# Delta-rule attention and a mixture of experts in one kernel: when the state, the normed rows and the next group's products are computed

## The chip, the core and the metric

One core of one Trainium2 chip. The metric is the device time of one execution in microseconds. Below, TensorE (PE) multiplies, ScalarE (ACT) and VectorE (DVE) read its results from PSUM, GpSimd (POOL) works from SBUF, and SyncE (SP) issues most DMAs.

## The reference

Eight sequences of 512 rows of 128 numbers go through two layers, each with a normalisation ahead of it and a residual sum behind it. The first is a gated delta rule over chunks (the recurrence runs over time), the second a top-p mixture of 8 experts with 512 hidden units.

```python
def step(S, inp):                       # attention, chunk by chunk
    A_i, vsc_i, wkd_i, rkd_i, intra_i, wkp_i, ced_i = inp
    v_new = A_i @ vsc_i - A_i @ wkd_i @ S
    o_i = rkd_i @ S + intra_i @ v_new
    S = ced_i[..., None, None] * S + wkp_i @ v_new
    return (S, o_i)
...
x = x + _L0_attn_ref(_layernorm(x, axis=-1), ...)
probs = jax.nn.softmax(xn @ Wr + br, axis=-1)          # xn = layernorm of x
gate = probs * keep                                    # top-p, sorted cumulative sum below 0.8
h = jax.nn.relu(jnp.einsum('bth,ehf->betf', xn, W1) + b1)
y = jnp.einsum('betf,efh->beth', h, W2) + b2
return x + jnp.einsum('bte,beth->bth', gate, y)
```

## The kernel before

The work is cut into 8 groups (n, h): n is one of four blocks of 128 rows (the recurrence runs over n), h one of two halves of four sequences. After a prologue (constants, keys of all blocks, weight scaling, attention of group 0) there are eight slots, one for each group's experts. Slot g computes the experts of group g, the *back* of group g+1's attention (what needs the state S), and the *front* of group g+3's (what does not need it). Slot 0 has two fronts, groups 2 and 3; slots 5 and 6 have no front, slot 7 has neither.

A slot has 32 units, one for each quarter (c) of each expert's (e) hidden units. In unit u TensorE makes the up product (L1573, three matmuls of 512 columns in fp16, as weights and rows are split in a high and a low part), and the down product (L1558, 12 matmuls of 128) of unit u-5, one of four tiles of an expert. ScalarE reads the up product twice with relu: as fp32 (hf, L670) and as the fp16 high part (hp, L674). VectorE makes the low part by subtraction (the *split*, L1189), and adds the down product of unit u-9, times its gates, to x (the *gather*, L1168). TensorE's up product of unit u waits for ScalarE's hp of unit u-2; ScalarE's hf of unit u for VectorE's split of unit u-2; the down product of an expert's first tile for the split of that expert's last quarter and for the gathers of the expert two before it.

The order on each engine is written out by hand. In unit u an engine does, after the up product's part: the gather or down product, then what the tables `BACK`, `FRONT` give for u, then (VectorE) the split, then the stages that `ROUTER_AT` (of the slot's own group) and `PREP_AT` (of the next group) give. `BACK_FIRST`, `FRONT_FIRST`, `FRONT_SECOND`, `PREP_FIRST` and `ROUTER_FIRST` hold for slot 0. The steps:

- front: gq (products of keys, L1356), d (decays, L1365; ScalarE's exponential dec, L586), v (L1375; ScalarE scales it to V, L570), lt and intra (VectorE's masked products, L902 and L909).
- back: ws and q (products with S), x0, t5, c5, va, lv, vn (a triangular solve; ScalarE scales vn to vnew, L570), o (output, which VectorE adds to x as x1, L984), sn (VectorE updates S with it, L973, at `s`).
- stages 0 to 4: statistics and normed rows xn (L1048 to L1075, into the tile rk); 5: TensorE's transposes (L1529) and ScalarE's high part of xp (L652); 6: VectorE's low part (L1080); 7: the router's product (L1535); 8 to 21: logits, softmax, top-p, gates; 27 and 28: the gates in three bf16 parts (gx, L1137 to L1144); 22, 24 and 26: gates turned (L1542, L658), times the second bias (L1548), added to x (L1149).

The attention steps share three PSUM banks (`ATT`). lt's result goes to HBM by four DMAs and comes back spread over partitions; GpSimd solves 32x32 blocks there (L489, L491) in the next slot, and SyncE brings the inverse back for x0 of the slot after. SyncE's queue, in order: store of a finished group, rows for a later one, the solve's return, lt's copies.

Slot 0 has more to do on ScalarE and VectorE: the high (`high_1`, `high_2`) and low parts (`split_low`) of the expert weights from expert 2 on, and the decays and betas of blocks 1 to 3. The first up product waits for xp's low part.

Of the kernel before, what the change touches and what calls it, by code (L numbers as in the profile page):

```python
# [23 lines left out]
P = 128  # L24
# [27 lines left out]
def preln_layer(nc, x_in, W_write, W_read, W_alpha, W_beta, A_log, dt_bias, Wr, br, W1, b1, W2, b2, out):  # L52
# [13 lines left out]
    with ctx:  # L66
# [50 lines left out]
        wdiag = sb("wdiag", [8, 8])  # L117

# [124 lines left out]
        def place(n, h):  # L243
# [17 lines left out]
        PREP_AT = {14: (0,), 16: (1,), 17: (2,), 18: (3,), 19: (4,), 21: (5,), 23: (6,), 24: (7,), 25: (8,), 26: (9,), 27: (10,)}  # L261
        PREP_FIRST = {22: (0,), 23: (1,), 24: (2,), 25: (3,), 26: (4,), 27: (5,), 29: (6,), 30: (7,), 31: (8, 9, 10)}


        ROUTER_AT = {0: (11, 12), 1: (13,), 2: (14,), 3: (15,), 4: (16,), 5: (17,), 6: (18, 19), 7: (20, 21), 8: (27,), 9: (28,),
                     10: (22,), 11: (24,), 12: (26,)}
        ROUTER_FIRST = {0: (7, 8), 1: (9, 10, 11), 2: (12, 13), 3: (14, 15), 4: (16, 17), 5: (18, 19), 6: (20, 21), 9: (27,),
                        10: (28,), 12: (22,), 14: (24,), 16: (26,)}
# [8 lines left out]
        FRONT = dict(gq=16, d=18, v=22, lt=21, intra=27)  # L277
        FRONT_FIRST = dict(gq=8, d=9, v=10, lt=10, intra=10)
        FRONT_SECOND = dict(gq=25, d=27, v=29, lt=30, intra=31)
        BACK = dict(ws=0, q=1, x0=0, t5=2, c5=4, va=6, lv=8, vn=10, o=12, sn=13, s=15)  # L280
        BACK_FIRST = dict(ws=None, q=None, x0=11, t5=13, c5=15, va=17, lv=18, vn=20, o=21, sn=22, s=23)
# [227 lines left out]
        def _(act):  # L509
# [151 lines left out]
            def slot(moe, back, front, rows, before):  # L661
                n, h = moe
                for u in range(UNITS):
                    e, c = divmod(u, FB)

                    act.wait_ge(m["up_ps"], done(n, h, UNITS, u))
                    act.wait_ge(m["hlo"], done(n, h, UNITS, u))
                    if before is None and u < 2:
                        act.wait_ge(w1_lo, u + 1)
                    act.activation(hf[u % 2], bank[UP[u % 2]][:, :], ACT.Relu, bias=b1s[:, e, c:c + 1],  # L670
                                   scale=H_SCALE).then_inc(m["hf"], 1)
                    if c == 0:
# [46 lines left out]
            pieces(0, 1, 2, 3, 4, 5)  # L719
# [4 lines left out]
            pieces(6)  # L724
            keep_rkT(2, 0)
            pieces(7)
            att_xt(0, 0, ATT_FIRST[0])
            keep_rkT(2, 1)
# [12 lines left out]
            high_2(1)  # L741
# [7 lines left out]
        def _(dve):  # L749
# [227 lines left out]
            def att_x1(n, h, bk, first=False):  # L977
# [6 lines left out]
                dve.tensor_tensor(xg(n, h), tl(bk[2]), xg(n, h), ALU.add).then_inc(att[h]["x1"], 1)  # L984
# [20 lines left out]
            def back_at(u, at, n, h):  # L1005
# [11 lines left out]
                if u == at["o"]:  # L1017
                    att_x1(n, h, ATT, first=at["ws"] is None)
                if u == at["s"]:
                    att_s(n, h, ATT[0])  # L1020
# [215 lines left out]
            def between(k, part):  # L1236
# [9 lines left out]
                if (k, part) == (3, 0):  # L1246
                    norms(1, 2)
                if (k, part) == (4, 1):
                    lengths(1)
                if (k, part) == (5, 0):  # L1250
                    read_keys(2, 0)
                if (k, part) == (5, 1):
                    read_keys(2, 1)
                    weight_bounds()
                if (k, part) == (6, 0):
                    weight_tops()
                    read_keys(3, 0)
# [37 lines left out]
            for q in range(UNITS - GATHER_LAG, UNITS):  # L1295
# [3 lines left out]
        def _(pe):  # L1299
# [194 lines left out]
            def back_at(u, at, n, h, ahead):  # L1494
# [56 lines left out]
            def down(group, e, i):  # L1551
                n, h = group
                if i == 0:
                    pe.wait_ge(m["hlo"], 2 + done(n, h, UNITS, e * FB + FB - 1))
                    pe.wait_ge(m["acc"], done(n, h, E, e))
                for c in range(FB):
                    for j, (a, w) in enumerate(((0, 0), (0, 1), (1, 0))):
                        ins = pe.matmul(dn(n, h, e, i), hp[e % 2][:, a, c, i * P:(i + 1) * P],  # L1558
                                        w2p[:, w, e, c, :], start=(c == 0 and j == 0),
                                        stop=(c == FB - 1 and j == 2))  # L1560
                if i == TILES - 1:
# [65 lines left out]
            def between(k, part):  # L1627
# [5 lines left out]
                if (k, part) == (4, 1):  # L1633
                    turn_rk(1, 1)
                if (k, part) == (5, 0):
                    alpha_beta(1, 0)
                if (k, part) == (5, 1):
                    turn_rk(2, 0)
                    alpha_beta(1, 1)
                if (k, part) == (6, 0):  # L1640
                    weight_tops()
                if (k, part) == (6, 1):
                    turn_rk(2, 1)
                    alpha_beta(2, 0)
                    weight_spread()
# [26 lines left out]
            for q in range(UNITS - DOWN_LAG, UNITS):  # L1672
                down((N - 1, 1), *divmod(q, TILES))

# [22 lines left out]
```

## Time and profile before

| | us |
|---|---|
| median of 3 runs | 547.75 (547.16 to 550.16) |
| the profiled execution | 547.81 |
| its span, first to last instruction | 546.0 |
| prologue, to the first up product | 71.46 |
| slot 0 | 65.53 |
| slots 1 to 4 | 61.02, 60.71, 61.03, 60.68 |
| slots 5, 6, 7 with the end | 57.14, 56.38, 52.05 |

A slot is counted here from its first up product to that of the next. Busy shares over the span: PE 91%, DVE 80%, ACT 77%, POOL 37%. Where an engine stands idle, the profile names what released it; a wait for several things is put down to the last.

### The profile page before, as it was taken

To read this page: it belongs to the slowest core of one execution; us is meant where nothing else is said; L and a number is where in the kernel's file an instruction comes from. 1 tells how busy PE (TensorE), PEld (TensorE's weight loads), DVE (VectorE), ACT (ScalarE), POOL (GpSimd) and SP (SyncE) were. 2 spreads that over 40 slices of the span, in tenths; PEclk is the share of its full clock that TensorE was granted. 3 is DMA by queue.
4 is the path that set the end of the run, shared out by engine and by line. 5 is a ranking of instruction groups with operands and counts; after the bars stand their busy time and mean duration, and the time that the engine had idled before them with its cause. 6 is when DMAs were issued, how large, how long until landed. Compare 5 with 4: busy or idle time off the path is not lost. (4 is left out here: it accounts for less than half of the span.)

```text
span 546.0 us, 13573 instructions
## 1 busy us (share of the span) xinstructions
PE 495.0 (91%) x5031; PEld 380.0 (70%) x5031; DVE 438.3 (80%) x1234; ACT 421.8 (77%) x775; POOL 203.6 (37%) x496
## 2 busy tenths in 40 slices
PE   8978969998999799988999799888997999889997
PEld 7967826776777577756876677666875687666675
DVE  5888778988988689786888689777989686878776
ACT  2565679877886789778887789778887888879994
POOL 7008620486088305870088205860188101000000
PEclk9799979999999999999999999999999999999999
DMA  7932100100200010002000100002000000000000
GB/s 207 271 88 79 46 23 4 43 20 7 50 21 20 17 40 20 22 7 49 2 20 20 36 20 20 21 7 50 2 21 1 11 2 20 1 2 2 20 3 20
DMA packets 32734, 18.26 MB, mean 33 GB/s; under 512 B 9884, under 2 KB 30748, under 8 KB 32668
## 3 DMA queue, kind: packets, MB, share of 16 engines
q1 hardware_dynamic: 32224, 17.19, 11.8%
q8 instruction: 40, 0.66, 0.5%
q10 hardware_dynamic: 444, 0.20, 0.1%
q14 instruction: 26, 0.21, 0.1%
HBM read 12.27 MB, written 5.12 MB: 32 GB/s over the span
## 5 line engine op out<-in xcount | busy, mean ns | idle before, releaser
L1558 PEld LDWEIGHTS bank<-w2p,hp 128*128 128x128 f16 x3072 | 190.6, 98 | 87.0 <-issue 19.8
L1189 DVE TENSOR_TENSOR hp<-w1f,hp 128x512 f16<-128x512 f32 x256 | 179.3, 700 | 70.1 <-ACT hp L674 67.9
L1558 PE MATMUL bank<-w2p,hp 128*128 128x128 f16 x3072 | 212.7, 219 | 20.6 <-DVE x_all L1168 20.4
L670 ACT ACTIVATE w1f<-bank,b1s 128x512 f32<-128x512 f32 x256 | 176.5, 690 | 57.0 <-PE bank L1573 44.7
L1573 PE MATMUL bank<-xp,w1p 128*128 128x512 f16 x768 | 209.5, 382 | 4.5 <-ACT hp L674 4.2
L674 ACT ACTIVATE hp<-bank,b1s 128x512 f16<-128x512 f32 x256 | 175.6, 686 | 0.0
L1573 PEld LDWEIGHTS bank<-xp,w1p 128*128 128x128 f16 x768 | 66.9, 98 | 42.4 <-ACT hp L674 6.0
L491 POOL TENSOR_TENSOR Yb<-Yb,Yt 128x120 f32<-128x120 f32 (+14 forms) x210 | 90.0, 429 | 16.5
L1168 DVE SCALAR_TENSOR_TENSOR x_all<-bank,gates,x_all 128x128 f32<-128x128 f32 x256 | 87.6, 343 | 2.4 <-PE bank L1558 0.6
L489 POOL TENSOR_TENSOR Yt<-Zb,Yb 128x120 f32<-128x120 f32 (+14 forms) x210 | 74.9, 357 | 16.5
L463 POOL TENSOR_TENSOR x_all<-Qs,x_all 128x512 f32<-128x512 f32 x6 | 8.5, 1416 | 150.9 <-ACT x_all L540 150.9
L1328 PE MATMUL bank<-ident 128*128 128x128 f32 x144 | 21.1, 306 | 1.6 <-POOL ident L403 1.6
L489 POOL TENSOR_TENSOR Yt<-Zb,unit 128x128 f32<-128x128 f32 x7 | 3.3, 478 | 49.0 <-DMA Zb<-lt_blocks 49.0
L1328 PEld LDWEIGHTS bank<-ident 128*128 128x128 f32 x144 | 19.8, 219 | 1.6 <-POOL ident L403 1.6
L540 ACT ACTIVATE x_all<-x_all,sc_nmr,sc_one 128x128 f32<-128x128 f32 x32 | 15.7, 499 | 0.0
L652 ACT ACTIVATE xp<-bank 128x512 f16<-128x512 f32 x8 | 4.8, 598 | 13.9 <-PE bank L1529 13.9
L570 ACT ACTIVATE V<-bank,sc_nrm 128x128 f32<-128x128 f32 x32 | 9.1, 369 | 4.5 <-PE bank L1375 4.4
L570 ACT ACTIVATE vnew<-bank,sc_beta 128x128 f32<-128x128 f32 x32 | 9.1, 369 | 2.1 <-PE bank L1463 2.1
L447 POOL TENSOR_TENSOR ldU<-upto,sc_ld 128x512 f32<-128x512 f32 x7 | 7.4, 1059 | 8.9 <-DVE ldU L1224 8.9
L535 ACT ACTIVATE rkT_all<-bank 128x512 f32<-128x512 f32 (+1 forms) x8 | 3.9, 491 | 8.7 <-PE bank L1306 8.7
L984 DVE TENSOR_TENSOR x_all<-bank,x_all 128x512 f32<-128x512 f32 x8 | 5.5, 692 | 6.3 <-PE bank L1470 6.3
L1375 PE MATMUL bank<-Wc,wkx 128*128 128x128 f32 x64 | 8.9, 282 | 1.8 <-ACT Qs L586 1.7
(232 smaller groups left out, 568.6 us busy)
## 6 DMA issues: line engine op xcount, KB each, us to landing
Zb<-lt_blocks SPq DMA_DIRECT2D x7, 512.0 KB, 4.5
x_all<-in_L_attn_out_dram SPq DMA_DIRECT2D x4, 512.0 KB, 5.7
w1f<-in_L_ffn_W_dram SPq DMA_DIRECT2D x1, 2048.0 KB, 10.7
w2f<-in_L_ffn_W_dram SPq DMA_DIRECT2D x8, 256.0 KB, 7.4
rk_rows<-rk SPq DMA_DIRECT2D x8, 256.0 KB, 2.5
out_dram<-x_all SPq DMA_DIRECT2D x7, 256.0 KB, 2.3
wkt<-rk_rows SPq DMA_DIRECT2D x6, 256.0 KB, 2.8
lt_blocks<-LT SPq DMA_DIRECT2D x28, 16.0 KB, 1.5
```

The source lines that it names most:

```text
L489: slink(pool.tensor_tensor(Yt[:, :, lo:W], Zb[:, j, lo:W].unsqueeze(1).to_broadcast([P, COLS, W - lo]), y[:, :, j:j + 1].to_broadcast([P, ...
L491: slink(pool.tensor_tensor(Yb[:, :, lo:W], y[:, :, lo:W], Yt[:, :, lo:W], ALU.subtract))
L540: act.activation(xg(n, h)[:, i, :], xg(n, h)[:, i, :], ACT.Identity, scale=col(sc["one"], n, h, i), bias=col(sc["nmr"], n, h, i)).then_inc ...
L570: ins = act.activation(dst[h][:, i, :], src[:, i, :], ACT.Copy, scale=col(sc[name], n, h, i))
L670: act.activation(hf[u % 2], bank[UP[u % 2]][:, :], ACT.Relu, bias=b1s[:, e, c:c + 1], scale=H_SCALE).then_inc(m["hf"], 1)
L674: act.activation(hp[e % 2][:, 0, c, :], bank[UP[u % 2]][:, :], ACT.Relu, bias=b1s[:, e, c:c + 1], scale=H_SCALE).then_inc(m["hhi"], 1)
L1168: ins = dve.scalar_tensor_tensor(xg(n, h)[:, i, :], dn(n, h, e, i), gates[h][:, i, e:e + 1], xg(n, h)[:, i, :], ALU.mult, ALU.add)
L1189: dve.tensor_tensor(hp[e % 2][:, 1, c, :], hf[u % 2], hp[e % 2][:, 0, c, :], ALU.subtract).then_inc(m["hlo"], 1)
L1328: pe.matmul(bank[b][:, 3 * P:4 * P], ident[:, :], ident[:, :], start=True, stop=True)
L1375: ins = pe.matmul(tl(bk[0])[:, i, :], wkx[h][:, i, 1:P + 1], Wc[:, :], start=True, stop=True)
L1558: ins = pe.matmul(dn(n, h, e, i), hp[e % 2][:, a, c, i * P:(i + 1) * P], w2p[:, w, e, c, :], start=(c == 0 and j == 0), stop=(c == FB - 1 ...
L1573: ins = pe.matmul(bank[UP[u % 2]][:, :], w1p[:, w, e, c * P:(c + 1) * P], xp[h][:, a, :, :].rearrange("p t c -> p (t c)"), start=(j == 0), ...
```

## The change

In a slot, the state S is updated later (unit 21 and not 15), behind the normed rows. To free banks for that, o and sn change banks, and the front's d and v are computed ahead of gq (15, 17, 23, where it was 18, 22, 16); lt moves from 21 to 28 and intra from 27 to 30. Stages 1 to 6 move one unit forward, the first gate pieces (27, 28) too. In slot 0 both fronts and the back start earlier, and the router's first stages are spread out. In the prologue ScalarE takes over the key rows of block 2, the weight bounds and scales are made during the triangular solve, one high part is written ahead of vnew, the first three stages precede the gate inputs, and a one-column exponential (`warm`) is put in front of the high part of xp, with the decays of blocks 1 to 3 behind it, no longer in slot 0. The last expert's down products of the last group go in two parts, three quarters for all tiles and then the fourth, and one gather goes ahead of the last split.

```diff
-        PREP_AT = {14: (0,), 16: (1,), 17: (2,), 18: (3,), 19: (4,), 21: (5,), 23: (6,), 24: (7,), 25: (8,), 26: (9,), 27: (10,)}
-        PREP_FIRST = {22: (0,), 23: (1,), 24: (2,), 25: (3,), 26: (4,), 27: (5,), 29: (6,), 30: (7,), 31: (8, 9, 10)}
+        PREP_AT = {14: (0,), 15: (1,), 16: (2,), 17: (3,), 18: (4,), 20: (5,), 22: (6,), 24: (7,), 25: (8,), 26: (9,), 27: (10,)}
+        PREP_FIRST = {19: (0,), 20: (1,), 21: (2,), 22: (3,), 23: (4,), 25: (5,), 27: (6,), 28: (7,), 29: (8,), 30: (9,), 31: (10,)}
...
-        ROUTER_AT = {0: (11, 12), 1: (13,), 2: (14,), 3: (15,), 4: (16,), 5: (17,), 6: (18, 19), 7: (20, 21), 8: (27,), 9: (28,),
+        ROUTER_AT = {0: (11, 12), 1: (13,), 2: (14,), 3: (15,), 4: (16,), 5: (17,), 6: (18, 19), 7: (20, 21, 27), 8: (28,),
                      10: (22,), 11: (24,), 12: (26,)}
-        ROUTER_FIRST = {0: (7, 8), 1: (9, 10, 11), 2: (12, 13), 3: (14, 15), 4: (16, 17), 5: (18, 19), 6: (20, 21), 9: (27,),
-                        10: (28,), 12: (22,), 14: (24,), 16: (26,)}
+        ROUTER_FIRST = {0: (7,), 1: (8,), 2: (9,), 3: (10, 11), 4: (12, 13), 5: (14, 15), 6: (16, 17), 7: (18, 19), 8: (20, 21),
+                        9: (27,), 10: (28,), 12: (22,), 14: (24,), 16: (26,)}
...
-        FRONT = dict(gq=16, d=18, v=22, lt=21, intra=27)
-        FRONT_FIRST = dict(gq=8, d=9, v=10, lt=10, intra=10)
-        FRONT_SECOND = dict(gq=25, d=27, v=29, lt=30, intra=31)
-        BACK = dict(ws=0, q=1, x0=0, t5=2, c5=4, va=6, lv=8, vn=10, o=12, sn=13, s=15)
-        BACK_FIRST = dict(ws=None, q=None, x0=11, t5=13, c5=15, va=17, lv=18, vn=20, o=21, sn=22, s=23)
+        FRONT = dict(d=15, v=17, gq=23, lt=28, intra=30)
+        FRONT_FIRST = dict(gq=4, d=5, v=6, lt=6, intra=7)
+        FRONT_SECOND = dict(d=21, v=23, gq=25, lt=29, intra=31)
+        BACK = dict(ws=0, q=1, x0=0, t5=2, c5=4, va=6, lv=8, vn=10, o=12, sn=13, s=21)
+        BACK_FIRST = dict(ws=None, q=None, x0=8, t5=9, c5=11, va=13, lv=14, vn=16, o=18, sn=19, s=22)
```

On ScalarE, in slot 0:

```diff
-                    if before is None and u == 0:
-                        decays_exp(1)
```

On ScalarE, in the prologue:

```diff
-            pieces(0, 1, 2, 3, 4, 5)
+            pieces(*range(2 * PIECES))
             for h in range(H):
                 read_keys(1, h)
...
+            for h in range(H):
+                read_keys(2, h)
             att_xt(0, 0, ATT_FIRST[0])
...
-            keep_rkT(3, 0)
-            att_vnew(0, 0, ATT_FIRST[0][0])
-            keep_rkT(3, 1)
             act.wait_ge(scale_ready, 3)
             high_1(0)
+            att_vnew(0, 0, ATT_FIRST[0][0])
+            keep_rkT(3, 0)
             high_1(1)
+            keep_rkT(3, 1)
             high_2(0)
+            high_1(2)
             gates_exp(1)
-            high_1(2)
+            high_2(1)
+            act.activation(warm[:, :], ones[:, 0:1], ACT.Exp)
             prep_at(5, 0, 0)
-            high_2(1)
+            decays_exp(1)
             high_1(3)
```

On VectorE, in the prologue (`weight_bounds`, `weight_tops` and `weight_scales` now stand within the triangular solve of group 0, `read_keys(2, h)` is gone):

```diff
-            read_keys(3, 1)
-            weight_scales()
+            for h in range(H):
+                read_keys(3, h)
             weight_small()
-            att_x1(0, 0, ATT_FIRST[0], first=True)
             split_low(0)
+            att_x1(0, 0, ATT_FIRST[0][2], first=True)
+            for u in range(3):
+                prep_at(u, 0, 0)
             gates_in(1)
-            for u in range(5):
+            for u in range(3, 5):
                 prep_at(u, 0, 0)
```

On VectorE, in the last slot:

```diff
                     if u >= GATHER_LAG:
                         gather(moe, *divmod(u - GATHER_LAG, TILES))
+                        if u == UNITS - 1 and not back:
+                            gather(moe, *divmod(UNITS - GATHER_LAG, TILES))
```

On TensorE:

```diff
                 if u == at["gq"]:
-                    pe.wait_ge(att[behind[1]]["x1"], 1 + nth(behind[0]))
-                    if at is FRONT_FIRST:
-                        pe.wait_ge(att[behind[1]]["S"], 1 + nth(behind[0]))
+                    pe.wait_ge(att[behind[1]]["S"], 1 + nth(behind[0]))
...
                 if u == at["d"]:
-                    pe.wait_ge(att[behind[1]]["S"], 1 + nth(behind[0]))
+                    pe.wait_ge(att[behind[1]]["x1"], 1 + nth(behind[0]))
...
-                    att_o(n, h, ATT[2])
+                    att_o(n, h, ATT[0])
...
-                    att_sn(n, h, ATT[0])
+                    att_sn(n, h, ATT[2])
...
-            for q in range(UNITS - DOWN_LAG, UNITS):
+            for q in range(UNITS - DOWN_LAG, UNITS - TILES):
                 down((N - 1, 1), *divmod(q, TILES))
+            for cs in (range(FB - 1), range(FB - 1, FB)):
+                for i in range(TILES):
+                    down((N - 1, 1), E - 1, i, cs)
```

## Rows read from the trace of the kernel before

**Rows 1.** Busy time by stretch: stretch, length, PE, PEld, DVE, ACT, POOL; PEclk, DMA, GB/s.
```profile
71.46:136.99 65.53, 57.37 (x543) 39.99 (x544) 56.04 (x141) 54.67 (x104) 27.88 (x64) 0.95 0.06 16
136.99:198.01 61.02, 56.38 (x594) 42.36 (x592) 50.45 (x137) 48.62 (x91) 28.54 (x65) 1.00 0.13 33
...
380.43:437.57 57.14, 52.75 (x576) 40.16 (x573) 46.74 (x125) 47.22 (x85) 27.31 (x63) 1.00 0.03 9
437.57:493.95 56.38, 52.73 (x576) 40.18 (x574) 44.45 (x125) 46.14 (x81) 1.41 (x1) 1.00 0.02 6
...
sum 546.00, PE 494.98 PEld 380.03 DVE 438.34 ACT 421.85 POOL 203.58; mean PE 55.00 PEld 42.23 DVE 48.70 ACT 46.87 POOL 22.62
```

**Rows 2.** Chain of work that ended last, slot 5: start us, us, what.
```profile
387.38 0.65 PE bank L1573 x3
388.03 0.67 PE bank L1558 x12
...
390.02 0.95 PE bank L1441 x8
```

**Rows 3.** Timeline of TensorE, slot 3: start, us, line, out<-in, [idle <-releaser].
```profile
281.39 0.42 PE L1542 MATMUL bank<-ident_b,gx 128*96 128x128 bf16 x4 [0.96 <-DVE gx L1144]
...
293.86 0.83 PE L1558 MATMUL bank<-w2p,hp 128*128 128x128 f16 x12 [0.42 <-DVE x_all L1168]
...
302.09 0.83 PE L1558 MATMUL bank<-w2p,hp 128*128 128x128 f16 x12 [1.67 <-DVE x_all L1168]
...
309.42 0.36 PE L1535 MATMUL bank<-wrp,xp 128*128 128x16 f16 x8 [1.16 <-DVE xp L1080]
...
316.45 0.83 PE L1558 MATMUL bank<-w2p,hp 128*128 128x128 f16 x12 [0.74 <-DVE x_all L1168]
```

**Rows 4.** Timeline of VectorE, slot 3.
```profile
278.56 0.45 DVE L1137 CAST gx<-gate 128x96 bf16<-128x96 f32 x1
...
291.70 1.11 DVE L973 SCALAR_TENSOR_TENSOR S<-S,sc_ced,bank 128x128 f32<-128x128 f32 x4
...
300.47 1.21 DVE L1075 TENSOR_SCALAR rk<-x_all,mmv,m_r 128x128 f32<-128x128 f32 x4
```

**Rows 5.** Timeline of SyncE's queue, slot 3.
```profile
308.73 1.85 SPq L323 DMA_DIRECT2D lt_blocks<-LT  x4
```

**Rows 6.** Timeline of GpSimd, slot 3.
```profile
275.16 0.40 POOL L489 TENSOR_TENSOR Yt<-Zb,unit 128x128 f32<-128x128 f32 x1
```

**Rows 7.** Timeline of TensorE, slot 5.
```profile
414.88 0.83 PE L1558 MATMUL bank<-w2p,hp 128*128 128x128 f16 x12 [1.28 <-DVE x_all L1168]
...
422.11 0.83 PE L1558 MATMUL bank<-w2p,hp 128*128 128x128 f16 x12 [1.79 <-DVE x_all L1168]
...
428.10 0.36 PE L1535 MATMUL bank<-wrp,xp 128*128 128x16 f16 x8 [0.77 <-DVE xp L1080]
```

**Rows 8.** Timeline of all engines, end of the prologue and start of slot 0.
```profile
60.35 0.69 DVE L984 TENSOR_TENSOR x_all<-bank,x_all 128x512 f32<-128x512 f32 x1 [1.05 <-PE bank L1470]
...
64.31 0.86 DVE L1048 BATCH_NORM_STATS2 mst<-x_all 128x6 f32<-128x128 f32 x4
...
69.84 0.60 ACT L652 ACTIVATE xp<-bank 128x512 f16<-128x512 f32 x1 [2.90 <-PE bank L1529]
...
73.64 1.28 ACT L557 ACT_TABLE_LOAD   x1
...
74.94 0.19 ACT L557 ACTIVATE sc_dexp<-bank 128x24 f32<-128x24 f32 x1
...
78.12 0.23 ACT L655 ACTIVATE pe_<-lg 128x32 f32<-128x32 f32 x1 [1.68 <-DVE lg L1095]
```

**Rows 9.** Timeline of TensorE, slot 0.
```profile
125.27 0.81 PE L1573 MATMUL bank<-xp,w1p 128*128 128x512 f16 x3
```

**Rows 10.** The same, start of slot 0 (PEclk: share of TensorE's clock granted).
```profile
76.00:78.00 2.00, 1.46 (x3) 0.28 (x3) 1.91 (x7) 0.44 (x1) 0.00 (x0) 0.50 0.00 0
```

**Rows 11.** Chain of work that ended last, its end.
```profile
540.27 2.85 PE bank L1558 x48
```

More of the change, by code:

```diff
@@ L117, in preln_layer @@
         wdiag = sb("wdiag", [8, 8])
+        warm = sb("warm", [P, 1])
         rk = [sb(f"rk{h}", [P, TILES, D]) for h in range(H)]
@@ L723, in _ @@
             keep_rkT(1, 1)
-            pieces(6)
-            keep_rkT(2, 0)
-            pieces(7)
+            for h in range(H):
+                read_keys(2, h)
             att_xt(0, 0, ATT_FIRST[0])
-            keep_rkT(2, 1)
+            for h in range(H):
+                keep_rkT(2, h)
             for i in range(TILES):
                 base(0, 0, i)
-            keep_rkT(3, 0)
-            att_vnew(0, 0, ATT_FIRST[0][0])
-            keep_rkT(3, 1)
             act.wait_ge(scale_ready, 3)
             high_1(0)
+            att_vnew(0, 0, ATT_FIRST[0][0])
+            keep_rkT(3, 0)
             high_1(1)
+            keep_rkT(3, 1)
             high_2(0)
+            high_1(2)
             gates_exp(1)
-            high_1(2)
+            high_2(1)
+            act.activation(warm[:, :], ones[:, 0:1], ACT.Exp)
             prep_at(5, 0, 0)
-            high_2(1)
+            decays_exp(1)
             high_1(3)
@@ L975, in att_s, with att_x1 @@
                 ins.then_inc(a["S"], 1)
-            def att_x1(n, h, bk, first=False):
+            def att_x1(n, h, b, first=False):
                 dve.wait_ge(att[h]["O_ps"], nth(n))
@@ L983, in att_x1 @@
                     dve.wait_ge(att[h]["based"], n + 1)
-                dve.tensor_tensor(xg(n, h), tl(bk[2]), xg(n, h), ALU.add).then_inc(att[h]["x1"], 1)
+                dve.tensor_tensor(xg(n, h), tl(b), xg(n, h), ALU.add).then_inc(att[h]["x1"], 1)
             def split_low(e):
@@ L1017, in back_at @@
                 if u == at["o"]:
-                    att_x1(n, h, ATT, first=at["ws"] is None)
+                    att_x1(n, h, ATT[0], first=at["ws"] is None)
                 if u == at["s"]:
-                    att_s(n, h, ATT[0])
+                    att_s(n, h, ATT[2])
             LINKS = 40
@@ L1247, in between @@
                     norms(1, 2)
+                if (k, part) == (4, 0):
+                    weight_bounds()
                 if (k, part) == (4, 1):
@@ L1250, in between @@
                 if (k, part) == (5, 0):
[L1251 to L1254, printed above, removed]
+                    weight_tops()
                 if (k, part) == (6, 0):
-                    weight_tops()
-                    read_keys(3, 0)
+                    weight_scales()
             att_lt(0, 0, ATT_FIRST[0])
@@ L1278, in _ @@
                 between(k, 1)
-            read_keys(3, 1)
-            weight_scales()
+            for h in range(H):
+                read_keys(3, h)
             weight_small()
-            att_x1(0, 0, ATT_FIRST[0], first=True)
             split_low(0)
+            att_x1(0, 0, ATT_FIRST[0][2], first=True)
+            for u in range(3):
+                prep_at(u, 0, 0)
             gates_in(1)
-            for u in range(5):
+            for u in range(3, 5):
                 prep_at(u, 0, 0)
@@ L1294, in _ @@
                 slot(*slot_of(g))
-            for q in range(UNITS - GATHER_LAG, UNITS):
+            for q in range(UNITS - GATHER_LAG + 1, UNITS):
                 gather((N - 1, 1), *divmod(q, TILES))
@@ L1549, in prep_at, with down @@
                     ins.then_inc(m["b2_ps"], 1)
-            def down(group, e, i):
+            def down(group, e, i, cs=range(FB)):
                 n, h = group
-                if i == 0:
-                    pe.wait_ge(m["hlo"], 2 + done(n, h, UNITS, e * FB + FB - 1))
+                if i == 0 or (n, h, e) == LAST:
+                    pe.wait_ge(m["hlo"], 2 + done(n, h, UNITS, e * FB + cs[-1]))
                     pe.wait_ge(m["acc"], done(n, h, E, e))
-                for c in range(FB):
+                for c in cs:
                     for j, (a, w) in enumerate(((0, 0), (0, 1), (1, 0))):
@@ L1560, in down @@
                                         stop=(c == FB - 1 and j == 2))
+                if cs[-1] < FB - 1:
+                    return
                 if i == TILES - 1:
@@ L1634, in between @@
                     turn_rk(1, 1)
+                    weight_tops()
                 if (k, part) == (5, 0):
@@ L1637, in between @@
                 if (k, part) == (5, 1):
-                    turn_rk(2, 0)
+                    weight_spread()
                     alpha_beta(1, 1)
                 if (k, part) == (6, 0):
-                    weight_tops()
+                    turn_rk(2, 0)
                 if (k, part) == (6, 1):
@@ L1644, in between @@
                     alpha_beta(2, 0)
-                    weight_spread()
             for k in range(1, LEVELS):
```

## The prediction

> **What bounds the kernel.** I read first the sums by stretch, then the chain of waits, then the timelines. The stretches [rows 1] are the prologue (to the first up product), slot 0, the four slots 1 to 4 that have a front and a back (61 us each; the first is shown), slots 5 and 6 without a front; slot 7 is the rest. TensorE is busy for 495 of 546 us, so it sets the pace, but VectorE (56.0 of 65.5 in slot 0, 50.4 of 61.0 in slot 1) and ScalarE are close behind. The chain [rows 2] gives TensorE's unit prices: up product 0.65, down product 0.67, attention product 0.95. A unit of the plain kind is 1.32.
>
> TensorE's timeline of slot 3 [rows 3] then shows where a slot is longer than its work: five waits of 0.96, 0.42, 1.67, 1.16 and 0.74. The timeline draws a down product 0.83 long, 0.16 more than its price in the chain, so each wait is some 0.15 longer than printed: 5.7 us of the slot. All end on VectorE (gates, gathers, xp's low part), and VectorE's own waits are for ScalarE: one loop from TensorE through ScalarE and VectorE back to TensorE, in which each engine is at most two units ahead. So a step costs what it puts into the loop ahead of the next gather or split, not its busy time. The same waits stand in slot 5 [rows 7].
>
> The terms below come from following the loop unit by unit, each engine in its program order, with the durations of the traced slot, from its start to its end.
>
> **Slots 1 to 4.** Five edits act.
> (a) The gate pieces (27, 28) one unit earlier. Two operations, the first 0.45 [rows 4] and the second about as long, now stand ahead of the gather of unit 8, for which the down product of unit 9 waits: +0.9 there. The wait for gx (0.96 + 0.16) goes. Of the 0.2 left nothing arrives: ScalarE copies the turned gates behind vnew, and that copy is late next. I take 0; bounds -0.5 and +0.5.
> (b, c) S (1.11 [rows 4]) leaves unit 15, where it stands ahead of the gather that TensorE awaits at unit 17; d goes to 15, v to 17 and the normed rows (xn, 1.21, and some 0.6 of small operations) to unit 18. The loop there, in trace time: TensorE reaches d at 290.4 and ends it at 291.6; ScalarE's dec (0.6) ends at 292.4, its two relus of unit 16 (a step of 0.58 each, with a drawn length of 0.69) at 293.7, those of unit 17 at 295.0; v ends at 295.2, V (1.14) at 296.5, the relus of unit 18 at 297.7; VectorE splits unit 18 by 298.5, does the small operations by 299.1 and xn by 300.25. In the trace xn ended at 301.68 [rows 4]. TensorE now meets it at the transposes of unit 20 and not at the gather of 21: it comes at 299.1, so 1.2 us of waiting stay, and 0.2 at the next down. Before it was 0.58 + 1.83. The up product of unit 22 starts at 302.2, not 303.2 (302.09 and the two pieces behind it): -1.0. Bounds 0 (the whole wait moves to unit 20) and -2.0.
> (d) The low part of xp at 22, while its product stays at 24, and gq, which ScalarE need not read, stands at 23 in place of v at 22. The low part is ready at 305.7, TensorE gets there at 307.1: the wait of 1.16 + 0.14 goes, -1.3. Bounds -0.6 and -1.3. gq now waits for S at 21; S ends some 1.5 us before TensorE comes.
> (e) intra leaves unit 27, so the wait before unit 29's down goes (0.74 + 0.16; I take 0.7 as the mean of the four slots): -0.7. lt and intra now stand at 28 and 30, ahead of the split of the units that open the next slot, and ws waits there for intra; intra ends 1.3 us before TensorE comes: 0. Without that margin each us late is one us per slot.
> lt moves from 21 to 28 with its four copies to HBM, the spread of them and GpSimd's solve behind. SyncE issued the copies only at 308.73, behind the return of the solve before [rows 5]; now it waits until about 314 and holds nothing else up, the next store being due in the next slot. The solve starts 16.4 us into a slot (275.16 [rows 6]), the spread lands some 5 us into it: hidden by about 11 us.
> Sum -3.0 a slot, bounds -1.2 and -4.3. Four slots: -12.0.
>
> **Slots 5 and 6.** No front. The waits at 17, 21 and 24 of slot 5 [rows 7] are 1.44, 1.95 and 0.93. By the same loop xn ends 1.85 earlier, unit 22 starts 1.4 earlier, and the wait for xp's low part goes: -2.3; slot 6, which is 0.8 shorter already [rows 1], -2.0. Sum -4.3, bounds -2 and -6.
>
> **Prologue.** VectorE adds x1 at 60.35 but starts on its statistics at 64.31 [rows 8]: between them the first low split, its wait for ScalarE's high part, and the gate inputs. ScalarE is to write that high part before vnew, and vnew is no longer behind a key copy that waits for TensorE: x1 comes near 59.5, statistics at 60.3. The gate inputs (0.8) go between steps 2 and 3, so xn ends near 65.8; before, near 69.0 (ScalarE's copy of the turned rows at 69.84, less 0.8). But ScalarE is late next: the gate exponentials wait for the gate inputs (63.6), and behind them stand two table loads, the logarithm, a weight conversion and the warm exponential, so xp's high part starts at 67.6, not 69.84 [rows 8]. The key rows moved to ScalarE fill a wait of it; the weight bounds, tops and scales fill VectorE's waits in the join. First up product at 69.2, not 71.46: -2.2; bounds -0.8 and -3.3 (ScalarE not last).
>
> The warm exponential pulls the table load forward: in slot 0 it took 1.28 with the decays starting 0.02 after its end [rows 8], so I charge 1.3 to ScalarE in the prologue. The Trainium skill (ScalarE: Activation LUTs, What ACT_TABLE_LOAD costs) puts a switch at 1.28 plus 1.38 of draining, 2.66; by that the sum below would be 1.4 less. The row shows no such drain: the load and the step to the decays are 1.30 together.
>
> **Slot 0.** The opening is starved: ScalarE loads the table in unit 0 and then waits 1.68 for the logits [rows 8]. With the load gone, and the logit steps spread one to a unit, ScalarE reaches unit 4 about 3 us sooner. Much is given back, since VectorE is then without a gap to unit 13 (lt, intra, x0 and t5 come earlier) and the gather behind xn still makes TensorE wait at unit 25. Followed to the end, unit 26 starts 53.8 us after the first up product, as before (125.27 [rows 9] less 71.46), but with 2.5 us done that stood behind it (second front's d 1.1, v 0.95, transposes 0.45), and some 0.2 of waiting for those rows saved: -2.7. Against this stands the clock: granted at half (1.2 of 2.4 GHz) in 76 to 78 [rows 10], where three products are drawn 1.46 long, after TensorE had mostly waited for ScalarE. The opening stays thin, and a half clock would now fall on units with down and front products. I charge 0.7 of the 2.7: -2.0; bounds +1 and -4.5.
>
> **Tail.** 48 products of 2.85 us start after the last gather of expert 5 and the last split [rows 11]. Now 36 of them (2.1) start at 539.2, when that gather, moved ahead of the split, is done; the last 12 (0.7) end at 541.9, not 543.1. The four last gathers and stores then follow each other, which costs 0.3: -0.9; bounds -0.4 and -1.5.
>
> Sum: -2.2 - 2.0 - 12.0 - 4.3 - 0.9 = -21.4, from the profiled execution's 547.81 (span 546.0 and 1.8 around it; the median of the runs is 547.75): 526.4.
>
> **Rivals.**
> A. The wait only moves: xn stays as late for TensorE at unit 20, and +0.9 at unit 9 is paid in full. Then slots 1 to 4 gain 1.2 each, 5 and 6 one each: 526.4 + 7.2 + 2.3 = 536. For it: the loop has 1.2 us of wait left at unit 20 even in my reckoning. Against: S, 1.11, does leave the stretch.
> B. The half clock covers units 5 to 9 of slot 0, and nothing of slot 0 is gained, or one us lost: 529. For it: the rows. The Trainium skill (TensorE: Matmul & The Clock Gate, Part 1) says the throttled state is the default that activity lifts; the trace agrees, at 0.50 behind the thin stretch [rows 10], and does not tell where the next one falls.
> C. More goes: the gate wait's 0.2 arrives, unit 20 finds xn ready: 4 a slot and 3 in slots 5 and 6: 520.7.
> D. Ahead of the table load ScalarE must first empty, and that costs as much again as the load itself (1.28 [rows 8]), on the way to the first up product: 527.7. Against: the 0.02 behind the load.
> E. Slower: lt and intra at the end, with S and the low part in the last third, make VectorE the bound; ws waits for intra at every slot start. VectorE's 50.4 us of a slot would have to fit 58. It decides when intra comes over 4.8 us later at each of five slot starts (21.4 + 2.7 over five) than I reckon; at 5.5 it is 526.4 + 27.5 = 553.9. Against: the 1.3 us of margin, and 50.4 is less than 58.
>
> **Numbers.** Forecast 0.58, A 0.18, B 0.08, C 0.08, D 0.04, E 0.04. The time is the forecast's, 526.4. The terms' bounds together give 515 to 541; all of them at one end at once is unlikely, so 519 to 537, which takes in A to D. The three runs lie within 0.5%, about what can be told from no change. Only E is slower; 0.03 for a mixture of A and B that leaves no more than 2.7 us. Faster 0.93, same 0.03, slower 0.04.
>
> **What would show it.** First up product near 69.2; slots 1 to 4 near 57.8, slots 5 and 6 near 54.6; slot 0 near 63.5. In a slot no wait at units 17, 24 and 29, one near 0.9 at unit 9, one near 1.2 at the transposes of 20, none for gx. Last piece of TensorE two pieces of 36 and 12. Wrong would be: a long wait at ws, a gq waiting for S, or a first up product near 71.

## The result, and the profile after

The changed kernel takes 523.79 us (median of 4 runs, 523.3 to 526.6) where the kernel before, on the same chip, takes 548.15 (547.16 to 550.16): ratio 0.956, interval 0.952 to 0.961. The forecast was 526.4, range 519 to 537. The profiled execution took 523.58, its span 521.8.

The stretches of the changed kernel, as in [rows 1] (first the prologue; then slots 0, 1, 3, 5, 6, and 7 with the tail):
```profile
0.00:68.57 68.57, 57.74 (x434) 52.53 (x434) 51.92 (x218) 41.23 (x98) 33.64 (x110) 1.00 0.49 138
68.57:131.56 62.99, 55.09 (x543) 39.52 (x544) 55.40 (x144) 53.53 (x99) 28.60 (x63) 1.00 0.09 22
131.56:189.41 57.85, 55.89 (x594) 42.55 (x592) 49.90 (x134) 48.43 (x91) 28.68 (x65) 1.00 0.09 24
246.98:304.50 57.52, 55.69 (x595) 42.52 (x593) 48.64 (x131) 48.39 (x90) 29.20 (x65) 1.00 0.09 24
362.00:416.62 54.62, 52.83 (x576) 40.10 (x574) 47.10 (x125) 47.05 (x85) 27.24 (x63) 1.00 0.07 19
416.62:470.57 53.95, 52.66 (x575) 40.16 (x573) 44.47 (x125) 46.08 (x81) 1.40 (x1) 1.00 0.02 7
470.57:521.75 51.18, 46.76 (x551) 34.15 (x548) 37.90 (x95) 42.04 (x67) 0.00 (x0) 1.00 0.04 12
```
TensorE's busy time in slot 1 is what it was (56.4, now 55.9); what went is its waiting. By stretch:

| stretch | before | after | change | forecast |
|---|---|---|---|---|
| prologue | 71.46 | 68.57 | -2.9 | -2.2 |
| slot 0 | 65.53 | 62.99 | -2.5 | -2.0 |
| slots 1 to 4 | 243.4 | 230.5 | -13.0 | -12.0 |
| slots 5 and 6 | 113.5 | 108.6 | -4.95 | -4.3 |
| slot 7 and tail | 52.05 | 51.18 | -0.9 | -0.9 |
| span | 546.0 | 521.75 | -24.25 | -21.4 |

TensorE's timeline of slot 3 answers [rows 3] (start, us, line, operands, idle and its releaser):
```profile
264.75 0.82 PE L1576 MATMUL bank<-xp,w1p 128*128 128x512 f16 x3
266.13 0.83 PE L1559 MATMUL bank<-w2p,hp 128*128 128x128 f16 x12 [0.55 <-DVE x_all L1169]
266.79 0.81 PE L1576 MATMUL bank<-xp,w1p 128*128 128x512 f16 x3
...
269.06 0.39 PE L1543 MATMUL bank<-ident_b,gx 128*96 128x128 bf16 x4
...
270.93 0.40 PE L1549 MATMUL bank<-b2p,gT 96*128 96x128 bf16 x4 [0.16 <-ACT gT L659]
...
288.27 0.66 PE L1530 MATMUL bank<-ident,rk 128*128 128x128 f32 x4 [1.12 <-DVE rk L1076]
...
295.04 0.35 PE L1536 MATMUL bank<-wrp,xp 128*128 128x16 f16 x8
...
305.81 1.11 PE L1387 MATMUL bank<-S,wkx 128*128 128x128 f32 x8
```
Of the five waits one is left in another place (1.12 at the transposes of unit 20), one is new (0.55 at unit 9), and the turned gates are late by 0.16. None stands at gx, at the gather of unit 17, at xp's low part or at unit 29. VectorE's timeline of the same slot:
```profile
265.11 0.20 DVE L1138 CAST gx<-gate 128x96 bf16<-128x96 f32 x1
265.34 0.38 DVE L1140 TENSOR_TENSOR gr<-gate,gx 128x32 f32<-128x32 f32 x1
...
286.89 1.32 DVE L1076 TENSOR_SCALAR rk<-x_all,mmv,m_r 128x128 f32<-128x128 f32 x4
...
290.11 1.11 DVE L974 SCALAR_TENSOR_TENSOR S<-S,sc_ced,bank 128x128 f32<-128x128 f32 x4
...
303.72 0.75 DVE L910 TENSOR_TENSOR intraT<-bank,dec 128x256 f32<-128x256 f32 x2
```
The first gate piece now takes 0.20, against 0.45 in [rows 4]; S stands behind the normed rows; intra ends about 1.3 us before ws starts (304.47 and 305.81).

To split a slot I take the intervals between the starts of up products, with the same products in each sum. Slot 3, before and after: units 9 to 11, 6.70 and 6.41 (-0.29); units 15 to 23, 17.76 and 16.74 (-1.02); unit 24, 2.85 and 1.52 (-1.33); unit 29, 2.22 and 1.35 (1.87 before in the other three slots: -0.6 as a mean).

### The profile page after: what moved, and what is told of

It is laid out like the page before. It is cut to its first block, busy times and chain, and to the rows that moved or that the text cites. A ratio compares the mean times of both kernels' runs of the same rounds, so it can differ in the third digit from the quotient of the medians.

```text
span 521.8 us, 13581 instructions
## 1 busy us (share of the span) xinstructions
PE 488.0 (94%) x5031; PEld 376.5 (72%) x5031; DVE 433.4 (83%) x1226; ACT 423.5 (81%) x784; POOL 206.6 (40%) x496
## 4 chain that ended last, share of the span: by engine, by line
PE 65%; DVE 21%; ACT 8%; issue 5%; DMA 1%; DVEq 0%
PE bank L1559 24%; PE bank L1576 22%; DVE hp L1192 5%; ACT hp L675 2%; ACT w1f L671 2%; DVE x_all L1169 2%; PE bank L1473 1%; PE bank L1480 1%; DVE rk L1076 1%; ACT vnew L571 1%; PE bank L1466 1%; PE bank L1387 1%; PE bank L1444 1%; PE bank L1436 1%; PE bank L1395 1%
## 5 line engine op out<-in xcount | busy, mean ns | idle before, releaser
L492 POOL TENSOR_TENSOR Yb<-Yb,Yt 128x120 f32<-128x120 f32 (+14 forms) x210 | 86.9, 414 | 16.5
L490 POOL TENSOR_TENSOR Yt<-Zb,Yb 128x120 f32<-128x120 f32 (+14 forms) x210 | 81.3, 387 | 16.5
L1530 PE MATMUL bank<-ident,rk 128*128 128x128 f32 x32 | 5.1, 283 | 5.9 <-DVE rk L1076 5.9
L1076 DVE TENSOR_SCALAR rk<-x_all,mmv,m_r 128x128 f32<-128x128 f32 x32 | 9.9, 371 | 0.3
```

The lines of the kernel that those rows point to most:

```text
L490: slink(pool.tensor_tensor(Yt[:, :, lo:W], Zb[:, j, lo:W].unsqueeze(1).to_broadcast([P, COLS, W - lo]), y[:, :, j:j + 1].to_broadcast([P, ...
L492: slink(pool.tensor_tensor(Yb[:, :, lo:W], y[:, :, lo:W], Yt[:, :, lo:W], ALU.subtract))
L1076: last = dve.tensor_scalar(xn[h][:, i, :], xg(n, h)[:, i, :], mmv[:, i, 0:1], mr_["r"][:, i:i + 1], ALU.subtract, ALU.mult)
```

## The experiments

In some executions, and not in others, TensorE is granted only half its clock (1.2 of 2.4 GHz; 0.50 in the rows) for some us of the prologue or of slot 0. This moves a time by up to 5.5 us: the executions of the run with early rows, below, took 515.49 at a mean granted clock of 1.000 and 520.96 at 0.987. So edits of the later slots are read from slot lengths, where the granted clock was 1.00; medians stand beside them.

**The later slots alone** (the kernel before with `FRONT`, `BACK`, `PREP_AT`, `ROUTER_AT`, the two accumulators swapped and their waits as in the change).

> The kernel before with only the tables of the later slots, the two accumulators that go with them and their waits changed; prologue, slot 0's tables and tail stay as they were. If the parts add up, slots 1 to 4 end at 57.6 each and slots 5 and 6 at 54.3 as in the changed kernel, the first up product stays at 71.5, and the time is 548.15 - 13.0 - 4.95 = 530.2 (by the forecast's terms, -12.0 and -4.3, it would be 531.9). Rival: the later slots gain because the reordered opening hands them engines that are further ahead; then they keep more of their waits and the time is 535 or more.

Measured 530.26 (529.4 to 532.3), ratio to before 0.967. Slots 1 to 4 are 57.90, 57.53, 57.60 and 57.53, slots 5 and 6 54.61 and 54.15, slot 0 65.54. The parts add up: 18 of the 24 us are the later slots', whatever the opening does. The other 6, of prologue, slot 0 and tail, are read from the stretches: of their edits only the early table load is undone in a run.

**Gate pieces back** (in `ROUTER_AT`; `...` marks what is left out of a line here and below).
```
-... 7: (20, 21, 27), 8: (28,), ...
+... 7: (20, 21), 8: (27,), 9: (28,), ...
```


> The changed kernel with the gate pieces back at units 8 and 9. The forecast's step (a): what the wait for gx costs again is what the wait at unit 9 gives back, 0 per slot, bounds -0.5 and +0.5 on each of seven slots: 523.8, between 520.3 and 527.3. Rival, from the intervals of units 8 to 11 in slot 3 of the two traces (9.6 us before, 8.9 after, less what the other units lost): the earlier place is worth 0.3 us a slot, so that undoing it costs 2 us: 525.8, with a wait of about 1 us for gx and none at unit 9's down product.

Measured 527.65; slots 1 to 5 are longer by 0.21, 0.22, 0.36, 0.26 and 0.29, slot 7 by 0.20: 1.5 in all, with TensorE waiting 0.95 for gx and not at unit 9. The rest of the 4 us is half clock: in the profiled execution it lengthens the prologue by 1.4 and slot 0 by 1.5. The earlier place is worth 0.27 a slot in slots 1 to 5; the forecast had 0.

**S back at unit 15** (`BACK`: `s=21` to `s=15`).

> The changed kernel with state S back at unit 15 in the slots with a predecessor, all else kept. By the forecast's step (b, c) S (1.11 us) stands again ahead of a gather that TensorE awaits at unit 17: 0.6 us of waiting there and a later xn, 0.6 to 1.0 us for each of six slots: 527.4 to 529.8. Rival: VectorE stands idle for 0.5 to 1.3 us at each of units 11 to 14 of the changed kernel, so S at 15 is taken up by that slack and costs nothing: 523.8, and S was moved only because the order of the products needed it.

Measured 530.11; the six slots are longer by 0.74, 0.73, 0.80, 0.78, 0.82 and 1.03, so S's place alone is 4.9 us. TensorE's timeline of its slot 3:
```profile
285.71 0.83 PE L1559 MATMUL bank<-w2p,hp 128*128 128x128 f16 x12 [0.74 <-DVE x_all L1169]
...
292.45 0.66 PE L1530 MATMUL bank<-ident,rk 128*128 128x128 f32 x4 [1.02 <-DVE rk L1076]
```
The wait at unit 17 is back, and the wait for the normed rows hardly shrinks. VectorE's idle time three units earlier does not absorb S.

**Low part back at unit 23** (`PREP_AT`: `22: (6,)` to `23: (6,)`).

> The changed kernel with the low part of xp back at unit 23, all else kept, so that gq (0.95 us) stands ahead of the router product at unit 24. If what step (d) gained (1.3 us a slot) came from the earlier low part, 0.35 us or more of a wait at unit 24 returns in each of six slots: 526 or more. If it came as well from gq, which now stands in the place where TensorE waited, gq covers nearly all: 523.8 to 524.5 and no wait at unit 24. Rival: one more operation of 1.2 us behind the split of unit 23 holds up the gather of unit 24 and so the down product of unit 25, and the time is 529 or more.

Measured 527.27, of which slot 0's half clock is 1.3. Slots 1 to 4 change by 0.02, -0.01, 0.08 and 0.05; slots 5 and 6, which have no gq, by 0.94 each, with this wait in slot 5:
```profile
409.42 0.36 PE L1536 MATMUL bank<-wrp,xp 128*128 128x16 f16 x8 [0.77 <-DVE xp L1081]
```
So in slots with a front gq at 23 alone covers the low part; its earlier unit pays only where there is no front. Each of the expectation's first two cases holds for some of the slots.

**lt and intra last** (`FRONT`: `lt=28, intra=30` to `lt=31, intra=31`).

> The changed kernel with lt and intra both in the last unit (31) of the slots that have a front. In slot 3 of the changed kernel intra ends at 304.4 and ws starts at 305.8, the forecast's margin of 1.3 as 1.4. Rival E's mechanism with a known lateness: the last gather of the slot ends near 305.0, lt (1.1) and intra (0.65) follow, so intra ends near 306.7 and ws waits 0.9 to 1.2 us at four slot starts: 527.4 to 528.6, with TensorE's wait for intra drawn in unit 0. If instead other slack covers the place (lt gone from unit 28 lets VectorE come earlier), no such wait and 523.8. The solve behind lt's copies, 4 us later, is taken to stay hidden in both.

Measured 528.11. Each of four slot starts has unit 0 at 3.28 where it was 2.26; this is that of slot 4:
```profile
308.77 1.16 PE L1387 MATMUL bank<-S,wkx 128*128 128x128 f32 x8 [0.81 <-DVE intraT L910]
```
Intra ended 2.3 us later, measured from the start of the next slot, and 1.02 of that came through: the margin is 1.25 us. Past it each us late costs one us a slot: in the first version with all readings (below) intra ends 0.31 later still at the start of slot 1, and unit 0 there is 3.59, 0.31 more. Rival E's mechanism is there; its premise, that VectorE comes so late, is not.

**No early table load** (the warm exponential out, the decays back in unit 0 of slot 0).

> The changed kernel without the warm exponential and with the decays' exponential back in unit 0 of slot 0, so that the table is loaded there. By the forecast a load costs 1.28 and nothing besides, but the transposes' filler products end at 66.3, so that ScalarE is not alone in being late for xp's high part: first up product 68.5, slot 0 longer by 0 to 1.3: 523.8 to 525.1. Rival D: a load also drains ScalarE for as long again, so that it takes 2.6 us out of the opening of slot 0: up to 526.4.

Measured 526.53 (524.21 in the one execution at a granted clock of 1.00). The first up product comes at 68.46, no sooner than with the load (68.57). The changed kernel's ScalarE and TensorE show why:
```profile
65.52 1.28 ACT L740 ACT_TABLE_LOAD   x1
66.82 0.20 ACT L740 ACTIVATE warm<-ones 128x1 f32<-128x1 f32 x1
66.95 0.60 ACT L653 ACTIVATE xp<-bank 128x512 f16<-128x512 f32 x1
```
```profile
61.76 4.71 PE L1331 MATMUL bank<-ident 128*128 128x128 f32 x40
66.31 0.60 PE L1530 MATMUL bank<-ident,rk 128*128 128x128 f32 x4
```
The filler products hold the transposes as long as the load holds ScalarE: two things end together ahead of xp's high part, and taking one away gives 0.1. In the version with all readings (below) the load is gone from there and, among other edits, the filler is 28 products in place of 40: the first up product comes at 67.02. In this run ScalarE loads the table in unit 0:
```profile
69.94 0.68 ACT L675 ACTIVATE hp<-bank,b1s 128x512 f16<-128x512 f32 x1
70.64 1.28 ACT L558 ACT_TABLE_LOAD   x1
71.93 0.19 ACT L558 ACTIVATE sc_dexp<-bank 128x24 f32<-128x24 f32 x1
```
The load starts 0.02 after one operation's end and the next starts 0.01 after its own: 1.28, and no draining beside it that could be seen. The Trainium skill (ScalarE: Activation LUTs, What ACT_TABLE_LOAD costs) adds 1.38 for that; the trace does not bear it out here. At full clock the run loses 0.2 to 1.3 against executions of the changed kernel (522.9 to 524.0); the median loses 3. In the profiled execution slot 0 is 3.7 longer: 2.1 of it by unit 12, where the starved opening drew a half clock (0.63 over 74 to 78), and 1.6 at unit 25, where a second one stands (0.60 over 122 to 126). So the median lies near rival D's 526.4, but the rows show two half clocks and no drain.

**The half clock in slot 0** (ten filler products ahead of the down product of unit 25).

> The changed kernel with ten products of the identity with itself in slot 0, ahead of the down product of unit 25 for which TensorE waits 2.6 us; nothing reads them. Theory: the half clock seen there in the three runs with one edit undone (gq 2.04 us in place of 1.11, the down product 1.44 in place of 0.83, unit 25 at 7.0 us in place of 5.5) comes of TensorE's idling, and TensorE kept busy stays at 1.0: gq 1.11, unit 25 at 5.5, slot 0 at 63.0, and executions at 523.3 to 524, also where one of the changed kernel was at 526.6. Rival: the granted clock falls at its own times, whatever TensorE does; then unit 25 is at 7 us in the profile as in the three runs, and the executions spread as before.

> The changed kernel, nothing edited, beside the version above on the same chip, for the spread of its executions: 523.3 to 524.0 where the mean granted clock is 1.00 and 525 to 527 at 0.99, the half clock costing 1.3 to 1.5 us wherever a stretch of it falls on the prologue's solve or on slot 0's unit 25. Rival: the spread has another cause, and times and clocks don't go together.

TensorE waits 2.6 us at that place, for the gather behind S and the normed rows. Of eight profiles of kernels with this slot 0, five had a half clock just behind the wait, three not; the run without the early load had one as well. The granted clock (after the busy times) of the same stretch in the changed kernel and in the run with the low part at 23:
```profile
119.50:123.50 4.00, 3.04 (x34) 2.71 (x35) 3.20 (x8) 0.94 (x3) 3.02 (x8) 1.00 0.00 0
```
```profile
119.50:123.50 4.00, 3.34 (x23) 3.37 (x24) 2.89 (x7) 0.00 (x0) 3.22 (x9) 0.57 0.00 0
```
gq there, in the changed kernel and in that run:
```profile
121.13 1.11 PE L1359 MATMUL bank<-wkx 128*128 128x129 f32 x8
```
```profile
121.39 2.04 PE L1359 MATMUL bank<-wkx 128*128 128x129 f32 x8
```
The unit takes 5.5 us at full clock and 6.9 to 7.1 with the half clock: 1.5 us. With filler it took 5.44 at a clock of 1.00, and the four executions lie within 1.2 us (523.33 to 524.49) where five of the changed kernel (523.50 as a median) spread over 3.3: 523.85, 522.90 and 523.50 at a mean granted clock of 1.000, 523.37 at 0.996, 526.22 at 0.990. The one long time has the one low clock. The filler does not touch the prologue's half clock: three of the four executions with it stand at a mean of 0.993, the profiled one with 0.50 over 16 to 18 and 30 to 32, and the median, 523.84, is the changed kernel's. That the idling brings the half clock of unit 25 fits all this, and on the chip of the filler run the three profiles without filler all had it. The Trainium skill (TensorE: Matmul & The Clock Gate, Part 1) says that the throttled state is the default and activity lifts it. But three profiles without filler had none either, three executions without it on that chip stand at 1.000 (524.21, 515.49 and 525.65, in three runs), and the four executions of the run with lt and intra last, without it, lie within 0.9 us. So one profile with filler does not prove it; the cause of this half clock stays open.

**What was left.** Two edits after the remaining waits. Normed rows early:
```
-14: (0,), 15: (1,), 16: (2,), 17: (3,), 18: (4,)
+12: (0,), 13: (1,), 14: (2,), 15: (3,), 16: (4, 29), 17: (30,)
```
Stages 29 and 30 are the two halves of xn, taken out of stage 4.

> The changed kernel with the normed rows' stages at units 12 to 17 in place of 14 to 18, the rows themselves in two halves at units 16 and 17 (VectorE stands idle 1.74, 0.55, 1.07 and 0.69 us at units 11 to 16). The wait of 1.1 to 1.2 us at the transposes of unit 20, which the forecast left standing as the price of the whole loop, goes: -1.3 in each of slots 1 to 4, -1.1 and -0.7 in slots 5 and 6, 516.8. Rival: the loop is full there and the same operations earlier only hold up the gathers for units 14 to 19; then the wait moves to a down product of units 17 to 19 and the time is 522 to 525.

Measured 519.54 (515.49 at a clock of 1.00). Slots 1 to 4 are shorter by 1.4 each, 5 and 6 by 0.97 and 0.87: 7.5 in all. The transposes of unit 20 no longer wait (its interval is 1.76, was 3.09), and units 15 to 19 keep theirs, but for 0.16 more at unit 17 of slot 5. The second edit is gate stages early (13 and 14 at unit 1, each later one a unit sooner up to 21, with 27 at 7):

> The changed kernel with the gate stages from the two comparisons on one unit earlier (units 1 to 6), so that only the two operations of the first gate piece stand in unit 7. The wait of 0.55 drawn (0.7 of interval) at unit 9's down product goes in slots 1 to 4 and 7 and 0.2 of it in slot 5: -3.7, 520.1. Rival: VectorE has no idle time over 0.5 us in units 0 to 6 of a slot, so the comparisons and the reduction hold up gathers there and TensorE waits as long in units 3 to 8: 523 to 526.

Measured 527.06, and slots 1 to 4 are 0.4 longer: the wait at unit 9 grew from 0.55 to 1.01. VectorE's and GpSimd's timelines of its slot 3:
```profile
262.93 1.25 DVE L1125 TENSOR_SCALAR k<-cumt 128x32 f32<-128x32 f32 x1
...
264.99 1.31 DVE L1192 TENSOR_TENSOR hp<-w1f,hp 128x512 f16<-128x512 f32 x1
```
```profile
262.74 1.40 POOL L464 TENSOR_TENSOR x_all<-Qs,x_all 128x512 f32<-128x512 f32 x1 [24.10 <-ACT x_all L541]
...
264.72 1.04 POOL L448 TENSOR_TENSOR ldU<-upto,sc_ld 128x512 f32<-128x512 f32 x1
```
In the changed kernel the same comparison takes 0.59 and the split 0.68. Here the comparison, moved one unit earlier, and the split, late behind it, start just after an operation of GpSimd and end after it. The rival of the expectation, held gathers in units 3 to 8, happened in slot 7 alone (0.45 more at unit 5); its direction came true for another reason.

**All readings together.** Early rows; gate scaling (21) behind 28 at unit 8; in slot 0 S at 26, gq at 28 and three weight splits behind unit 24; in the prologue no warm exponential, conversions in ScalarE's waits, fewer filler products ahead of the transposes and ten where TensorE waited. Then three numbers mended:
```
-FRONT_SECOND = dict(..., gq=28, lt=30, intra=31)
+FRONT_SECOND = dict(..., gq=28, lt=29, intra=30)
-BACK_FIRST = dict(..., s=26)
+BACK_FIRST = dict(..., s=25)
```


> A version built on the readings: normed rows in two halves at units 16 and 17 (as in the run with early rows, -7.4 by its slots); the gates' scaling one unit later, behind the last gate piece, so that 0.43 less stands ahead of the gather awaited at unit 9 (-0.4 in five slots); in slot 0 state S at 26, gq at 28 and three of VectorE's weight splits (0.74 each) behind the gather that TensorE awaits at unit 25 (its wait of 2.6 nearly gone: -2); in the prologue two conversions put into ScalarE's waits, the warm exponential out, the table load between xp's high part and the first relu, the filler products cut so that the transposes follow the rows (first up product 67.2, -1.4), and ten filler products where TensorE waited ahead of a half clock. Sum -12.8: 511. If the opening of slot 0 starves behind the later table load, as in the run without the warm exponential, 1.5 to 2 us of it are lost again: 513. If VectorE is full at units 14 to 17 of slot 0 or the later split of the last experts' weights holds up their products, slot 0 gains nothing: 513 to 515.

> The version with all readings put in, with three numbers of slot 0 mended: S at 25 in place of 26, so that gq at 28 finds it ready (0.9 us of unit 28), lt at 29 and intra at 30 in place of 30 and 31, so that ws of slot 1 finds intra ready (1.1 us of unit 0). Expected -2.0 against that version: 510.1 at a granted clock of 1.00, 512.2 as a median. Rival: S at 25 comes ahead of the gather that TensorE awaits and gives its 1.1 back: 513.

The first measured 514.19 (512.06 at a clock of 1.00; first up product 67.02, slot 0 60.85), the second 513.39, ratio to before 0.935 (0.933 to 0.937), and 523.50 for the changed kernel on the same chip: 10 us less. Both miss what was expected of them (511, and 512.2 as a median). The second is near its rival's 513, but not for the rival's reason, as unit 25 of slot 0 keeps its 2.7 (5.5 in the changed kernel). The mending gave 1.3 at ws of slot 1 but not the 0.9 at unit 28, where TensorE waits for xp's low part and not for S; and unit 9 of slots 1 to 3, 1.59 in the first, is 2.03 in the second. Slots 3 and 4 of the second show the cause, in VectorE's and GpSimd's timelines:
```profile
260.00 0.45 DVE L1139 CAST gx<-gate 128x96 bf16<-128x96 f32 x1
...
316.12 0.21 DVE L1139 CAST gx<-gate 128x96 bf16<-128x96 f32 x1
```
```profile
260.00 0.39 POOL L490 TENSOR_TENSOR Yt<-Zb,Yb 128x120 f32<-128x120 f32 x1
...
316.11 0.46 POOL L490 TENSOR_TENSOR Yt<-Zb,Yb 128x120 f32<-128x120 f32 x1
```
Both start together, to 0.01 us, and one of them waits for the other: VectorE's in slot 3, where the cast ends 0.06 after GpSimd's operation (unit 9 at 2.03), GpSimd's in slot 4 (1.59). The order in which the rows draw the two starts does not tell which of them waits.

## Why the prediction was right, and where it was not

- **(b, c) S and the normed rows: right.** -1.0 forecast, -1.02 measured in slot 3, and the wait of 1.2 that was to stay stands at the transposes of 20 (1.12). Undoing S alone costs 0.73 to 1.03 a slot. Rival A falls: the wait did not only move. But the 1.2 was no price of the loop: rows started two units earlier and halved take it away.
- **(d) low part: right in size** (-1.3, measured -1.33), with the cause shared out wrongly for slots with a front, where gq alone is enough; without a front the earlier unit is worth 0.94 of 0.94.
- **(e) intra: right** (-0.7, measured -0.6); the margin of 1.3 at ws, on which rival E hung, measured 1.25.
- **(a) gate pieces: mis-sized.** Forecast 0 (+0.9 against -1.1, 0.2 lost again), measured -0.27. The term that failed is the +0.9, two operations of 0.45 each. They took 0.58, and unit 9 grew by 0.52 (1.52 to 2.04), while unit 10 shrank by 1.15 (3.64 to 2.49) and unit 11, where the turned gates are the next to be late, grew by 0.34. The first of the two is the cast that takes 0.45 or 0.21 in the rows of the last version, by what GpSimd does beside it. [rows 4] has its longer form: it ends, at 279.01, just behind this operation in GpSimd's timeline of the kernel before, and in slot 6, where GpSimd stands idle, the same cast takes 0.20 there:
```profile
277.97 0.97 POOL L491 TENSOR_TENSOR Yb<-Yb,Yt 128x116 f32<-128x116 f32 x1
```
```profile
456.78 0.20 DVE L1137 CAST gx<-gate 128x96 bf16<-128x96 f32 x1
```
So 0.45 was the price at one place of the schedule and not the operation's own.
- **Slots 5 and 6: right** (-2.3 and -2.0, measured -2.5 and -2.4). In slot 5, units 15 to 23 gave 1.33 (1.4 forecast) and unit 24 gave 0.94; the other 0.25 is the gate pieces'.
- **Prologue: -2.9 where -2.2 was forecast.** 0.6 of it is not the change's: before, the clock was at half (0.57 over 14 to 22 us), in the changed kernel's profile at 1.00, and LT, which nothing had touched, comes 0.6 sooner. The runs with S back at 15 and with gate stages early have the changed prologue and the same 0.57 over 14 to 22: their first up products come at 69.11 and 69.12, against a forecast of 69.2. Like with like, the change is -2.35. ScalarE's being the next to be late was half the story; the filler products on TensorE, which the forecast did not name, end with it.
- **Slot 0: -2.5 where -2.0 was forecast.** The 0.7 charged for a half clock is the term that missed: the profiled execution has none (chain alone -2.7). Where one comes, it falls on unit 25 and costs 1.5, and slot 0 gains 0.9 to 1.3; as a mean over the eight profiles that is a charge of 0.9, so the execution that was measured was lucky. Rival B's place, units 5 to 9, had no half clock in any of the eight.
- **Slot 7 and tail: -0.9 as forecast, but partly by luck.** 0.2 of it is the gate pieces', at units 9 and 10, which the forecast had at 0. From the last up product on it is 9.05 before and 8.39 after: -0.66 for -0.9. TensorE's last product ends 1.06 sooner after that up product (1.2 forecast), as in every profile of this tail; the last store then spreads the end, 8.37 to 8.95 with the new tail, 9.05 and 9.27 with the old. The two pieces that were to show it are not there: TensorE's end is drawn as one run of products without a gap.
- **Rival C** came in part (the gates), **D** not at all: the load is 1.28 here as there.

## What to carry to other kernels

Follow a loop of engines unit by unit, and price an operation by what waits behind it: S cost 0.8 a slot at unit 15, and at 21 no wait of TensorE stands behind it (units 21 and 22 take 1.38 and 1.32). A wait that such a reckoning leaves over is the next thing to attack, not a limit: 7.5 of the 10 us found afterwards lay there. Before crediting an opening or an edit, look at the granted clock of the same stretch in both traces.

## What the runs showed of the hardware

An operation of VectorE can take twice its time or more beside one of GpSimd. The gate cast (128x96) is there 112 times in the fourteen traces of this case. 91 times it takes 0.20 to 0.21; 21 times it takes 0.43 to 0.45, and each of these begins while an operation of GpSimd runs and ends 0.06 to 0.07 after that one's end. The comparison takes 0.17 to 0.18 where GpSimd is idle. Its 0.59 in slots 1 to 4 is a time beside GpSimd already, and one unit earlier it is 1.25; each of the longer ones ends 0.03 to 0.04 after an operation of GpSimd. The split, 1.31 in place of 0.68, ends behind an operation of GpSimd as well (266.30 and 265.76). The Trainium skill (SBUF — State Buffer, SBUF: two separate sides) says that GpSimd shares a port pair with an operation of VectorE that is in a two-port mode, or that has two inputs in SBUF while GpSimd reads SBUF; whichever starts first locks the pair for its whole instruction, and the other one blocks. The ends above agree. So a duration read from one place of a schedule need not hold one unit further.
